# A GRU recommender on one core: the opening steps rewritten, with x in plain fp32 and the late weights loaded after the first row

**Profiler page.** How to read it: one execution, slowest core, us unless ns; L and a number is a source line. 1 busy time by engine, 2 the same in 40 slices (tenths; PEclk the granted TensorE clock), 3 DMA queues, 4 the chain that set the end, 5 groups by cost and what they waited for, 6 DMA issues and landing times.

```text
span 577.0 us, 7053 instructions
## 1 busy us (share of the span) xinstructions
PE 541.7 (94%) x2185; PEld 348.8 (60%) x2185; DVE 468.4 (81%) x780; ACT 290.1 (50%) x456; POOL 237.2 (41%) x269
## 2 busy tenths in 40 slices
PE   3877999999999999999999999999999999998983
PEld 1543675665666765766756756756756657755670
DVE  5668888888898898888888888978888888886575
ACT  1443555555555555555555545555545555554450
POOL 6777554363453543543534535444444443000000
PEclk9999999999999999999999999999999999999995
DMA  5423401322332213222213214213104215002100
GB/s 113 53 52 46 114 24 30 95 30 31 86 32 56 62 32 84 33 30 91 32 23 93 34 20 98 30 18 101 27 20 104 25 23 101 1 1 73 39 2 0
DMA packets 15739, 28.26 MB, mean 49 GB/s; under 512 B 5302, under 2 KB 5687, under 8 KB 15724
## 3 DMA queue, kind: packets, MB, share of 16 engines
q0 software_dynamic: 6656, 13.64, 17.0%
q1 hardware_dynamic: 9068, 14.44, 8.0%
HBM read 27.96 MB, written 0.11 MB: 49 GB/s over the span
## 4 chain that ended last, share of the span: by engine, by line
PE 79%; DVE 9%; POOL 5%; ACT 3%; issue 3%; DMA 1%; DVEq 0%
PE ps_a L735 7%; PE ps_a L749 7%; PE ps_au L738 5%; PE ps_a L633 4%; POOL rows L304 4%; PE ps_z L633 4%; PE ps_a L635 4%; PE ps_a L634 4%; PE ps_z L634 4%; PE ps_z L635 4%; PE ps_x L624 3%; PE ps_att L676 2%; PE ps_att L680 2%; PE ps_r L719 2%; PE ps_att L669 2%
## 5 line engine op out<-in xcount | busy, mean ns | idle before, releaser
L304 POOL DMA_INDIRECT rows<-recent_emb,idx_now x200 | 216.3, 1082 | 62.4 <-issue 59.4
L336 POOL TENSOR_TENSOR pace<-identity 128x1 f32<-128x1 f32 x41 | 8.4, 206 | 177.8 <-DVE h L543 177.7
L549 DVE TENSOR_TENSOR h_lo<-h,h_hi 128x512 fp32r<-128x512 f32 x50 | 34.7, 693 | 36.3 <-ACT h_hi L404 36.3
L413 ACT ACTIVATE hhat<-ps_a,sm 128x512 f32<-128x512 f32 x45 | 31.0, 688 | 60.4 <-PE ps_a L749 60.4
L386 ACT ACTIVATE z<-ps_z,bias_z 128x512 f32<-128x512 f32 x50 | 34.4, 689 | 44.5 <-PE ps_z L635 41.3
L400 ACT ACTIVATE au<-ps_au,sm 128x512 f32<-128x512 f32 x50 | 34.5, 690 | 36.3 <-PE ps_au L738 36.3
L533 DVE TENSOR_TENSOR rh<-ar,ah 128x512 f32<-128x512 f32 (+1 forms) x55 | 35.2, 640 | 19.3 <-ACT ar L397 19.2
L397 ACT ACTIVATE ar<-ps_a,sm 128x512 f32<-128x512 f32 (+1 forms) x50 | 32.9, 659 | 35.1 <-PE ps_a L735 22.9
L735 PE MATMUL ps_a<-ah,w 128*128 128x512 f32 x90 | 46.0, 592 | 0.0
L738 PE MATMUL ps_au<-ah,w 128*128 128x512 f32 x90 | 46.0, 592 | 0.0
L749 PE MATMUL ps_a<-rh,w 128*128 128x512 f32 x90 | 45.9, 592 | 0.0
(11 more groups left out here) (173 smaller groups left out, 1295.9 us busy)
## 6 DMA issues: line engine op xcount, KB each, us to landing
score_all<-score_dram SPq DMA_DIRECT2D x50, 256.0 KB, 3.8
rows<-recent_emb,idx_now POOLq DMA_INDIRECT x200, 3.5
w<-weights SPq DMA_DIRECT2D x2, 384.0 KB, 3.7
score_dram<-score SPq DMA_DIRECT2D x13, 8.0 KB
w<-weights SPq DMA_DIRECT2D x1, 192.0 KB, 2.6
idx_raw<-recent_idx SPq DMA_DIRECT2D x1, 100.0 KB, 2.0
w<-att_w SPq DMA_DIRECT2D x1, 64.0 KB, 3.7
w_diag<-att_w SPq DMA_DIRECT2D x4, 4.0 KB, 2.8
```

The source lines that it names most:

```text
L304: nc.gpsimd.indirect_dma_start(rows[:, k % RING, c, :], None, recent_emb, bass.IndirectOffsetOnAxis(ap=idx_now[:, (k // AHEAD) % 2, k % AH ...
L549: nc.vector.tensor_tensor(h_lo[:, slot, :], h[:, slot, :], h_hi[:, slot, :].bitcast(fp32), ALU.subtract).then_inc(h_lo_ready, 1)
```

**Timings so far.**

| what | value |
|---|---|
| time, median of 3 runs | 580.32 us (578.48 to 580.44) |
| the profiled execution's own time, and its span | 578.85 us, 577.0 us |
| PE busy | 541.7 us (94%) |
| DVE busy | 468.4 us (81%) |
| ACT busy | 290.1 us (50%) |
| POOL busy | 237.2 us (41%) |
| mean granted TensorE clock | 0.99 |

**Computes.**

```python
c_e = cand_emb[candidate_features[:, 0]]
r_e = recent_emb[t][recent_features[:, t]]            # one gather for every step t
def gru_step(h, x):                                   # 50 steps, one after the other
    gi, gh = x @ W_ih.T + b_ih, h @ W_hh.T + b_hh     # each 512 x 384: r, z, n
    r, z = sigmoid(i_r + h_r), sigmoid(i_z + h_z)
    n = tanh(i_n + r * h_n)
    return (1 - z) * n + z * h
unit = concat([hs, c_e, hs - c_e, hs * c_e])          # attention on every state
a = prelu(prelu(unit @ W1 + b1) @ W2 + b2)
att = sigmoid(a @ W3 + b3)
def aug_step(h, (x, s)):                              # a second recurrence over hs and att
    r, u = sigmoid([x, h] @ Wr + br), sigmoid([x, h] @ Wu + bu) * s
    return (1 - u) * h + u * tanh([r * h, x] @ Wh + bh)
out = dnn([u_e, c_e, h_final])                        # batch norm, prelu, three layers
```

**Modification.** In the opening, x is copied once from ps_x by ScalarE to the new tile x_t, and the three input gates of steps 0 to 4 are plain fp32 products of it with w; the split into x_hi and x_lo begins with x of step 5. The index computation writes the first eight steps' indices straight to idx_now, without copies on GpSimd. In the list of TensorE, the turns of x for steps 2 to 6 and of the candidate stand at other places, and the product of the candidate's weights stands after the turn of x of step 4. The six GRU weight blocks come in one transfer; the nine others and the attention's weights are sent for once the rows of step 0 have landed, and are split or combined on VectorE at the end of steps 0 and 1.

```diff
-            sp.dma_start(w[:, 0:INPUT, :], weights[:, 0:INPUT, :]).then_inc(input_w_loaded, 16)
-            sp.dma_start(w[:, INPUT:SPLIT, :], weights[:, INPUT:SPLIT, :]).then_inc(w_loaded, 16)
+            sp.dma_start(w[:, 0:EARLY, :], weights[:, 0:EARLY, :]).then_inc(early_w_loaded, 16)
             sp.dma_start(sm[:], small).then_inc(small_loaded, 16)
-            sp.dma_start(w[:, SPLIT:WEIGHTS, :], weights[:, SPLIT:WEIGHTS, :]).then_inc(rest_w_loaded, 16)
+            sp.wait_ge(gathered[0], 16 * NC)
+            sp.dma_start(w[:, EARLY:WEIGHTS, :], weights[:, EARLY:WEIGHTS, :]).then_inc(w_loaded, 16)
...
             pool.wait_ge(idx_ready, 1)
-            place_indices(0, 0)
-            pool.wait_ge(idx_copied, 1)
-            gather(0, 0)
-            pool.wait_ge(idx_ready, 3)
-            place_indices(0, AHEAD)
-            pool.wait_ge(idx_copied, 2)
-            for k in range(1, AHEAD):
+            for k in range(AHEAD):
                 gather(0, k)
+            pool.wait_ge(idx_ready, 4)
             gather_fixed(1, cand_emb)
...
+            def copy_x(k):
+                act.wait_ge(x_turned, k + 1)
+                nc.scalar.activation(x_t[:, k % 2, :], ps_x[:], ACT.Copy).then_inc(x_copied, 1)
...
+                if opening(i, k) and k == 0:
+                    attention_weights()
+                if opening(i, k) and k == 1:
+                    split_weights(slice(EARLY, SPLIT), w_loaded, 2)
                 if opening(i, k) and k == G - 1:
-                    product(i, 1)
-                    dve.wait_ge(cand_done, 1)
-                    nc.vector.tensor_scalar(att_c[:], ps_au[:], col(ATT_B1), None, ALU.add).then_inc(att_c_ready, 1)
-                    product(i, 2)
+                    dve.wait_ge(fix_copied, 1)
+                    for j in range(G - 1):
+                        product(i, j)
...
+            def opening_gates(k):
+                x = x_t[:, k % 2, :]
+                pe.wait_ge(x_copied, k + 1)
+                for ps, block_, read, last in ((ps_r, W_IR, r_ready, r_done), (ps_nx, W_IN, n_pre_ready, nx_done),
+                                               (ps_z, W_IZ, z_ready, z_done)):
+                    count(pe, read, k)
+                    open_ = ps is ps_nx or k > 0
+                    ins = mm(ps[:], w[:, block_, :], x, start=open_, stop=ps is ps_nx or k == 0)
+                    if ps is ps_nx or k == 0:
+                        ins.then_inc(last, 1)
...
             def opening_step(i, k):
...
+                mm(ps_nh[:], w[:, W_HN, :], h[:, prev, :], start=True, stop=True).then_inc(nh_done, 1)
+                if k == 1:
+                    pe.wait_ge(x_copied, 2)
+                    turn_x(0, 2)
+                mm(ps_z[:], w[:, W_HZ, :], h[:, prev, :], start=False, stop=True).then_inc(z_done, 1)
                 if k == G - 1:
+                    pe.wait_ge(fix_gathered[1], 16 * NC)
+                    turn(fix_rows[:, 1], ps_att, fix_turned)
+                    pe.wait_ge(x_copied, 4)
+                    turn_x(0, 4)
                     pe.wait_ge(fix_copied, 1)
+                    pe.wait_ge(att_w_ready, 1)
                     mm(ps_au[:], w1_c[:].rearrange("p g a -> p (g a)"), cand_t[:], start=True, stop=True)\
                         .then_inc(cand_done, 1)
-                if k == G:
-                    attention_1(i, k - 1)
-                input_gate(i, k + 1, ps_r, W_IR, r_ready, False)
-                if k < LAG - 1:
-                    input_gate(i, k + 1, ps_nx, W_IN, n_pre_ready, True).then_inc(nx_done, 1)
-                input_gate(i, k + 1, ps_z, W_IZ, z_ready, False)
-                if k == G - 2:
-                    pe.wait_ge(fix_gathered[1], 16 * NC)
-                    turn(fix_rows[:, 1], ps_att, fix_turned)
-                pe.wait_ge(x_lo_ready, k + 2)
-                turn_x(i, k + 2)
-                if k == G:
+                if k < LAG - 1:
+                    opening_gates(k + 1)
+                if k == 1:
+                    pe.wait_ge(x_copied, 3)
+                    turn_x(0, 3)
+                if k == LAG - 1:
+                    pe.wait_ge(x_copied, LAG)
+                    turn_x(0, LAG)
+                    attention_1(i, k - 1)
+                    pe.wait_ge(w_loaded, 16)
+                    pe.wait_ge(w_ready, 2)
+                    pe.wait_ge(aug_zeroed, 1)
+                    input_gate(i, k + 1, ps_r, W_IR, r_ready, False)
+                    input_gate(i, k + 1, ps_z, W_IZ, z_ready, False)
                     attention_2(i, k - 1)
+                    turn_x(0, LAG + 1)
```

More of the change, by code:

```diff
@@ L46 @@
 SPLIT = W_ARH
-INPUT = W_IN + 1
+EARLY = W_HN + 1
 def recommender(nc, recent_idx, user_idx, cand_idx, user_emb, cand_emb, recent_emb,
@@ L95, in recommender @@
         fix_rows = sb("fix_rows", [P, 2, NC, P])
+        x_t = sb("x_t", [P, 2, B])
         x_hi = sb("x_hi", [P, 2, B], fp32r)
@@ L156, in recommender @@
         ps_a = bank("ps_a")
-        fix_idx_loaded, input_w_loaded, rest_w_loaded = map(
-            sem, ("fix_idx_loaded", "input_w_loaded", "rest_w_loaded"))
+        fix_idx_loaded, early_w_loaded = map(sem, ("fix_idx_loaded", "early_w_loaded"))
         idx_loaded, small_loaded, w_loaded, att_loaded, dnn_loaded = map(
@@ L172, in recommender @@
             sem, ("fix_turned", "fix_copied", "cand_done", "att_c_ready", "att_w_ready"))
-        x_turned, x_hi_ready, x_lo_ready = map(sem, ("x_turned", "x_hi_ready", "x_lo_ready"))
+        x_turned, x_copied, x_hi_ready, x_lo_ready = map(sem, ("x_turned", "x_copied", "x_hi_ready", "x_lo_ready"))
         nx_done, r_done, nh_done, z_done = map(sem, ("nx_done", "r_done", "nh_done", "z_done"))
@@ L330, in step @@
                     place_indices(i, k + 1 + AHEAD)
-                    pool.wait_ge(idx_copied, (RING // AHEAD) * i + (k + 1) // AHEAD + 2)
+                    pool.wait_ge(idx_copied, (RING // AHEAD) * i + (k + 1) // AHEAD)
                 if exists(i, k + AHEAD):
@@ L355, in _ @@
             act.wait_ge(table_loaded, 1)
-            split_x(0, 0)
+            copy_x(0)
             act.wait_ge(small_loaded, 16)
@@ L373, in step @@
                     nc.scalar.activation(user_t[:], ps_x[:], ACT.Copy).then_inc(fix_copied, 1)
+                if opening(i, k) and k == 2:
+                    copy_x(3)
                 if gru:
@@ L376, in step @@
                     nc.scalar.activation(r[:], ps_r[:], ACT.Sigmoid, bias=bias_r[:]).then_inc(r_ready, 1)
-                if opening(i, k) and k == G - 1:
-                    act.wait_ge(fix_turned, 1)
-                    nc.scalar.activation(cand_t[:], ps_att[:], ACT.Copy).then_inc(fix_copied, 1)
+                if opening(i, k) and k == 1:
+                    copy_x(2)
                 if scores_later(i, k):
@@ L386, in step @@
                     nc.scalar.activation(z[:], ps_z[:], ACT.Sigmoid, bias=bias_z[:]).then_inc(z_ready, 1)
-                if opening(i, k) and k == 0:
-                    split_x(0, 1)
                 if gru:
@@ L391, in step @@
                     nc.scalar.activation(n[:], n_pre[:], ACT.Tanh, bias=col(IH_N)).then_inc(n_ready, 1)
-                if opening(i, k) and k < LAG - 1:
-                    split_x(i, k + 2)
+                if opening(i, k) and k == 0:
+                    copy_x(1)
+                if opening(i, k) and k == G - 1:
+                    act.wait_ge(fix_turned, 1)
+                    nc.scalar.activation(cand_t[:], ps_att[:], ACT.Copy).then_inc(fix_copied, 1)
+                    copy_x(4)
+                if opening(i, k) and k == LAG - 1:
+                    split_x(i, k + 1)
                 if aug:
@@ L443, in _ @@
             dve.wait_ge(idx_loaded, 16)
-            for steps_ in (slice(0, AHEAD), slice(AHEAD, T)):
+            for steps_, placed in ((slice(0, AHEAD), idx_now[:, 0]), (slice(AHEAD, 2 * AHEAD), idx_now[:, 1]),
+                                   (slice(2 * AHEAD, T), idx_all[:, 2 * AHEAD:T, :])):
                 raw, neg, flt = (a[:, steps_, :] for a in (idx_raw, idx_neg, idx_flt))
@@ L450, in _ @@
                 dve.wait_ge(offsets_made, 1)
-                nc.vector.tensor_tensor(idx_all[:, steps_, :], flt, idx_off[:, steps_, :], ALU.add).then_inc(idx_ready, 1)
+                nc.vector.tensor_tensor(placed, flt, idx_off[:, steps_, :], ALU.add).then_inc(idx_ready, 1)
             dve.wait_ge(fix_idx_loaded, 32)
@@ L457, in _, with split_weights @@
             last.then_inc(idx_ready, 1)
-            parts = (slice(0, INPUT), slice(INPUT, SPLIT))
-            for part, arrived in zip(parts, (input_w_loaded, w_loaded)):
+            def split_weights(part, arrived, done):
                 dve.wait_ge(arrived, 16)
                 nc.vector.tensor_copy(w_hi[:, part, :], w[:, part, :]).then_inc(setup_step, 1)
-                dve.wait_ge(setup_step, 1 if part is parts[0] else 2)
+                dve.wait_ge(setup_step, done)
```

(40 more changed lines are left out.)

**Effect.** Change in run time: +0.32%.

The changed kernel takes 581.98 us (median of 20 runs, 580.24 to 584.84), the kernel before 580.38 us (20 runs). The ratio is 1.0032, with a 95% interval of 1.0018 to 1.0047: slower by 1.6 us. The profiled execution took 580.95 us at a span of 579.1 us, 2.1 us over the span before.

What follows compares the result with a forecast made beforehand. The opening was taken as held by GpSimd's gathers, then TensorE as gapless from about 58 us. Earlier states, partly given back, put nx 2 us earlier: 580.3 - 2 = 578.3 us; predicted 578.2 us, range 575.6 to 580.6.

Steps and rivals of the forecast that it cites:

- TensorE has no gap from 58 us on: TensorE, busy 10.00 of 10.00 us between 57 and 67 us: the change is worth what it moves nx of step 5.
- The rows come 0.5 to 0.7 us earlier without the index copies: GpSimd's gathers in the opening: with two index copies off its list, the gathered rows land 0.5 to 0.7 us earlier.
- The recurrent gates of step 3 no longer stand behind the turn of x of step 4: TensorE's order in step 3: gates run at about 34 us, before 37.78 us; state of step 3 some 4 us earlier.
- The state of step 4 comes at 50.5 us: End of step 4: its state comes near 50.5 us, before 54.2 us, after part of the gain is given back.
- x of step 5 is split behind the state: Between state of step 4 and nx: gates (1.4 us), second attention layer and a turn now precede step 5.
- The way it could be slower: Opening: late weights delay rows of steps 1 and 2, VectorE's wait pushes each opening step 3 to 4 us; 582 us.
- the forecast nx: First gapless TensorE product, in step 5: to start at about 56 us, 2 us earlier than before (57.94 us).

**Why the prediction was wrong.**

The forecast was 578.2 us, 2 us faster, with a range up to 580.6 us; measured were 581.98 us, 1.6 us slower. That is within 0.5% of the kernel before, to which the forecast gave its largest chance, but on the other side and above the range. The main cause is the place of one instruction: the split of x of step 5 stands behind the state of step 4 in VectorE's list. TensorE waits 3.73 us for it, its clock falls to half, and the gates of step 5, the second attention layer and a turn run one after the other behind the state. With the split alone moved ahead of the first attention layer the changed kernel took 577.49 us, at a ratio of 0.9953 to the kernel before; with it alone moved back, the kernel before took 586.53 us, at 1.0122. In the traces nx of step 5 (the input product of its n gate, from which on TensorE runs without gaps for some 30 us) moves by 3.9 us earlier and 5.3 us later in these two runs; the 1.7 us that the second loses beyond that are half clock at the end of the recurrence.

- *TensorE has no gap from 58 us on, so what nx of step 5 moves, all moves.* Right: nx came 2.05 us late, the last state 2.08 us, the span grew by 2.1 us. It does not hold for every variant: in three traces the clock fell to half once more at the end of the recurrence, behind an idle 2.1 us behind which it stayed full in the other five, and the last products came 1.5 to 1.7 us later than nx alone would put them.
- *The rows come 0.5 to 0.7 us earlier without the index copies.* Too large and without effect: the gathers started 0.24 us earlier, as they now wait for VectorE's write of the indices, and at the fifth of them nothing was left (9.75 us for 9.63 us), since the fourth took 1.39 us for 0.94 us; and the rows of step 5 were not waited for, their turn at 46.67 us following TensorE's own work.
- *The recurrent gates of step 3 no longer stand behind the turn of x of step 4.* Right in kind: they ran at 35.69 us for 37.78 us, and the wait of 2.59 us for those rows is gone. But the forecast had them at about 34 us: the state of step 2, which they need, was done at 35.64 us, 0.9 us later than before (34.78 us), where it was taken to come earlier.
- *The state of step 4 comes at 50.5 us.* It came at 51.99 us, 2.2 us earlier than before but 1.5 us later than forecast. The forecast has no term for TensorE's clock. The gates of step 0 took 5.1 us, where three pairs of passes at full clock take 2.6 us: the clock stood at 0.50 from 12 to 18 us, after TensorE had been idle for 2.4 us until the rows landed. Full clock there alone did not give the time back: with that idle time filled by other products the wait for the rows of step 1 lowered the clock instead, and the kernel took 583.34 us. With the late weights sent for at once as well, the gates of step 1 ran 1.6 us earlier and the state of step 4 came at 50.63 us, about the forecast. So the half clock of step 0 and the rows of step 1 that the late load holds up are together nearly all of the 1.5 us, though taking away either alone brought nothing.
- *x of step 5 is split behind the state, so its gates, the second attention layer and a turn stand ahead of step 5, and nx comes 5.5 us after the state.* This is the step that failed. The order was seen, but its price was set too low: 8.0 us were measured. About 1.5 us of the difference is the half clock: with the idle time filled by products that nothing reads, the stretch took 6.5 us and nx came at 58.67 us. The other 1.0 us was mis-sized at full clock. There the stretch is 0.9 us until the split is through, 1.5 us of gates, 1.0 us of the second attention layer and 3.2 us behind it: two ScalarE passes, one of VectorE and the third layer. The third layer stands ahead of nx in TensorE's list, so whatever holds the second layer up holds nx up through all of these. In the kernel before the second layer started ahead of the state (53.64 us for 54.18 us). The forecast gives a price to the gates alone (1.4 us); which of the others it set too low is not on record.
- *The way it could be slower: late weights that hold up the rows of steps 1 and 2, at 582 us.* The time came, the cause did not: that 582 us was met is chance. The late load did delay the rows of step 1, from about 17.9 to 19.1 us, but under the slow gates of step 0; sent for at once, with nothing else changed, it left nx at 60.20 us, and the kernel took 581.16 us, at 1.0012 (0.9998 to 1.0026). VectorE did not wait for the attention's weights.

Of the 4.0 us between the forecast nx (56.0 us) and the measured one, 1.5 us lie ahead of the state of step 4 and 2.5 us behind it. Without the misplaced split nx came at 56.06 us, 1.9 us ahead of the kernel before. So the remainder of the change is worth what the forecast had put on the whole; that this meets its 56 us is chance, as the state came later (52.36 us) and the stretch behind it was another, 3.7 us long.

The Trainium skill, page "TensorE: Matmul & The Clock Gate", section "HAM oscillation — how this bites in real kernels", says that a wait between bursts of products throttles TensorE again, so that the next burst starts slowly. The trace agrees: 0.50 behind an idle 3.73 us, 1.00 with that time filled.

Left open: why half of the changed kernel's runs lie above 582.5 us while the profiled one took 580.95 us. Their mean granted clock is lower (0.977 to 0.979 against 0.980 to 0.987), which fits a longer stretch at half clock, and the traces of the variants show two that come and go: 1.5 to 1.7 us at the end of the recurrence, and 0.6 us and more at the second attention layer of step 4. But none of those runs was traced, so this is not shown.

**What to carry to other kernels.**

When a state is made earlier, follow what the next stage needs that does not depend on the state: work put behind it in an in-order list turns from filler into path. Here the input gates of the next step needed only x, and one place in VectorE's list decided between 0.5% faster and 0.3% slower. And when an idle stretch of TensorE is priced, price the products after it at half clock as well (here 1.5 us behind an idle 3.7 us), or give it work that has to be done anyway; making one step faster can merely move the idle time, and the clock's fall, to the next.

**What the runs showed of the hardware.**

The same idle time was followed by half clock of different length: behind 3.73 to 4.07 us of idleness the first products ran at half clock in all five traces that have it, but in the changed kernel the clock was full again at about 56 us, 3 us later, and in the kernel before with its split moved only past 60 us, 6 us later, so the second attention layer took 1.26 us in one and 1.91 us in the other. The Trainium skill, page "TensorE: Matmul & The Clock Gate", section "What's actually happening", calls the length of the slow start run-variable; these traces fit that, though each is of another kernel.

A shorter idle time went either way: behind 2.1 us at the end of the recurrence, with the same products around it, the clock stayed full in five traces and fell to half in three (eight products of the attention took 1.07 us in the one and 1.71 to 1.97 us in the other).

A wait of 2.76 us for rows, with a short turn and a further 0.69 us of idleness behind it, brought the clock down for the whole next set of gates (2.07 us a pair for 1.12 us); with the wait at 1.20 us it stayed full.

The granted clock of the profile misses part of it: in the kernel before it reads 1.00 from the start, though the fp32 passes up to 15 us took 1,061 ns and later ones 592 ns. The Trainium skill, page "TensorE: Matmul & The Clock Gate", section "Seeing it yourself", warns that the trace's events of the clock gate can be unreliable; the durations of like products are the check.
